# Attention times v with 256-column products over two blocks, and the tail products in two sets around them

## The edit

The chunk products of two blocks that use the same copy of v become one product of 256 columns (8 for a tile in place of 16), whose moving operand is read in runs of 32 columns, in the order head, block, query. A PSUM bank now holds both blocks of one pair of kv heads. The tail products keep their size and number, but run in two sets of 8: one ahead of the chunk products, one behind them, with a wait for the first set between the chunk products and the second set. The copies of y read and write runs of 64 in place of 32.

```diff
-        s_tl, s_ts, s_y = sem("tails_transposed"), sem("tailT_stored"), sem("attended")
+        s_tl, s_ts, s_ta, s_y = sem("tails_transposed"), sem("tailT_stored"), sem("first_tails_attended"), sem("attended")
...
         def y_of(m):
-            return ps[:, B_Y + 2 * m:B_Y + 2 * m + 2, 0:PAIRS * P].rearrange("p n (c q) -> p n c q", c=YC)
+            return ps[:, B_Y + 2 * m:B_Y + 2 * m + 2, 0:4 * 2 * QUARTER].rearrange("p r (h q) -> p r h q", h=REP)
 
         def by_block(yT, T, m):
-            return yT[:, T % 2].rearrange("p c (n q) -> p n c q", n=BLOCKS)[:, 2 * m:2 * m + 2]
+            return yT[:, T % 2, :, 2 * QUARTER * m:2 * QUARTER * (m + 1)].rearrange("p (r h) q -> p r h q", r=PAIRS)
...
-                tailed = [n for n in range(BLOCKS) if slot(T) or n % 2]
-                for p in range(PAIRS):
+                opened = set()
+
+                def bank(p, m, half):
+                    first = (p, m, half) not in opened
+                    opened.add((p, m, half))
+                    return ps[HD * half:HD * half + HD, B_Y + 2 * m + p, 0:4 * 2 * QUARTER].rearrange("d (h i q) -> d h i q", h=REP, i=2), first
+
+                def tail_passes(odd_pair):
                     for n in range(BLOCKS):
+                        if not slot(T) and n % 2 == 0:
+                            continue
                         m, i = divmod(n, 2)
+                        p = odd_pair if i else 1 - odd_pair
+                        keys = slice(QUARTER * n, QUARTER * n + QUARTER)
+                        v = v_own[keys, (T if i else T - 1) % DEEP]
                         for half in range(2):
                             cols = slice(HD * (2 * p + half), HD * (2 * p + half) + HD)
-                            last = nc.tensor.matmul(ps[HD * half:HD * half + HD, B_Y + n, P * p:P * p + P], v_skew[:, T % DEEP, m, cols], pT[:, T % 2, CHUNKS * p + m, i, half],
-                                                    start=p == 0, stop=n not in tailed, skip_group_check=True)
+                            out, first = bank(p, m, half)
+                            last = nc.tensor.matmul(out[:, :, i], v[:, cols], tailT[keys, T % 2, p, half].rearrange("k (h q) -> k h q", h=REP),
+                                                    start=first, stop=False, skip_group_check=True)
+                    return last
+
+                tail_passes(0).then_inc(s_ta, 1)
                 for p in range(PAIRS):
-                    for n in tailed:
-                        keys = slice(QUARTER * n, QUARTER * n + QUARTER)
-                        v = v_own[keys, (T if n % 2 else T - 1) % DEEP]
+                    for m in range(CHUNKS):
+                        probs = pT[:, T % 2, CHUNKS * p + m]
                         for half in range(2):
                             cols = slice(HD * (2 * p + half), HD * (2 * p + half) + HD)
-                            last = nc.tensor.matmul(ps[HD * half:HD * half + HD, B_Y + n, P * p:P * p + P], v[:, cols], tailT[keys, T % 2, p, half],
-                                                    start=False, stop=True, skip_group_check=True)
-                last.then_inc(s_y, 1)
+                            out, first = bank(p, m, half)
+                            nc.tensor.matmul(out, v_skew[:, T % DEEP, m, cols], probs[:, :, half].rearrange("k i (h q) -> k h i q", h=REP),
+                                             start=first, stop=False, skip_group_check=True)
+
+                pe.wait_ge(s_ta, done(T))
+                tail_passes(1).then_inc(s_y, 1)
```

## What the kernel has to compute

```python
def attn(x, wq, wk, wv, wo, q_norm_w, k_norm_w):      # 16 heads, 4 kv heads, HD 64, window 128
    q, k, v = (x @ wq.T), (x @ wk.T), (x @ wv.T)      # reshaped to heads of 64
    q, k = rmsnorm(q, q_norm_w), rmsnorm(k, k_norm_w)
    k, v = jnp.repeat(k, 4, axis=2), jnp.repeat(v, 4, axis=2)
    scores = jnp.einsum('bqhd,bkhd->bhqk', q, k) / 8.0
    mask = (i >= j) & (i - j < 128)
    attn = softmax(jnp.where(mask, scores, -inf))
    y = jnp.einsum('bhqk,bkhd->bqhd', attn, v)        # the product that the change rewrites
    return y @ wo.T
x = x + attn(layernorm(x), ...)                       # x: 32 sequences of 512 x 256, float32
x = x + ffn(layernorm(x), ...)                        # dense 256 x 256 plus 8 gated LoRA experts
```

## The kernel as it stood

| | before |
|---|---|
| time, median of 3 runs | 308.07 us |
| time of the profiled execution | 306.73 us |
| span of its slowest core | 304.9 us |
| TensorE matmul busy | 294.2 us, 96% |
| TensorE weight loads busy | 259.6 us, 85% |
| ScalarE busy | 243.8 us, 80% |
| GpSimd busy | 211.0 us, 69% |
| VectorE busy | 204.0 us, 67% |
| granted TensorE clock | tenths of 9 in every slice; mean 0.999 to 1.0 on all cores |

### Its profile

How to read it: one execution, slowest core, us unless ns; L and a number is a source line. 1 busy time by engine, 2 the same in 40 slices (tenths; PEclk the granted TensorE clock), 3 DMA queues, 4 the chain that set the end, 5 groups by cost and what they waited for, 6 DMA issues and landing times.

```text
span 304.9 us, 9199 instructions; the slowest of 8 cores (303.5 to 304.9 us)
## 1 busy us (share of the span) xinstructions
PE 294.2 (96%) x2914; PEld 259.6 (85%) x2914; DVE 204.0 (67%) x979; ACT 243.8 (80%) x840; POOL 211.0 (69%) x254
## 2 busy tenths in 40 slices
PE   6888999999999999999999999999999999999995
PEld 6766778889898989889898988989898988989984
DVE  5798758576765768576665868577567757675555
ACT  3589999888977888787988788788888978879432
POOL 5097999868869676767968676786867676755300
PEclk9999999999999999999999999999999999999999
DMA  6950000100001020200102021000101010000001
GB/s 141 285 161 17 22 3 3 48 7 17 21 3 54 2 69 4 60 11 9 48 2 71 1 83 44 19 19 3 52 3 54 1 44 14 14 24 19 8 11 53
DMA packets 11567, 11.61 MB, mean 38 GB/s; under 512 B 1664, under 2 KB 10752, under 8 KB 11520
## 3 DMA queue, kind: packets, MB, share of 16 engines
q1 hardware_dynamic: 11520, 11.03, 12.5%
HBM read 5.25 MB, written 2.10 MB: 24 GB/s over the span
## 4 chain that ended last, share of the span: by engine, by line
PE 85%; POOL 5%; issue 2%; DMA 2%; DVE 2%; ACT 1%; SPq 1%; POOLq 0%; ACTq 0%
PE ps L834 15%; PE ps L836 13%; PE ps L835 13%; PE ps L879 11%; PE ps L912 10%; PE ps L888 9%; PE ps L840 8%; PE ps L920 3%; PE ps L897 2%; DMA w_plain<-w_qkv 2%; POOL q_r L281 2%; POOL soft L312 1%; POOL q_raw L288 1%; DVE soft L633 1%; POOL k_r L275 1%
## 5 line engine op out<-in xcount | busy, mean ns | idle before, releaser
L434 ACT ACTIVATE soft<-soft,neg_max 128x160 f32<-128x160 f32 (+4 forms) x256 | 102.5, 411 | 9.6 <-DVE neg_max L633 9.6
L312 POOL TENSOR_TENSOR soft<-soft,rden 128x512 f32<-128x512 f32 x64 | 66.6, 1041 | 34.2 <-DVE rden L640 34.2
L633 DVE CUSTOM_DVE_ANT_0 soft<-ps,mask_band 128x160 f32<-128x160 f32 (+4 forms) x256 | 58.5, 300 | 19.0 <-PE ps L879 19.0
L281 POOL TENSOR_TENSOR q_r<-q_ms,minus_half 128x8 f32<-128x8 f32 x32 | 52.8, 1650 | 5.5 <-DVE q_ms L616 5.5
L434 ACT ACTIVATION_READ_ACCUMULATOR soft<-soft,neg_max 128x1 f32 x256 | 50.8, 198 | 0.0
L445 ACT ACTIVATE w_plain<-ps 128x512 f32<-128x512 f32 x64 | 37.6, 595 | 11.3 <-PE ps L888 11.3
L834 PE MATMUL ps<-wqkv_h,xT_h 128*128 128x512 f32 x96 | 40.9, 426 | 1.1 <-DVE xT_l L584 1.1
L888 PE MATMUL ps<-ident,soft 128*128 128x128 f32 x256 | 38.5, 273 | 0.7 <-POOL soft L312 0.7
L879 PE MATMUL ps<-kT,qT 64*128 64x160 f32 (+4 forms) x512 | 38.1, 297 | 0.7 <-ACT kT L401 0.6
L834 PE MATMUL ps<-wo_h,yT_h 128*128 128x256 f32 x128 | 38.7, 303 | 0.0
L836 PE MATMUL ps<-wqkv_l,xT_h 128*128 128x512 f32 x96 | 37.9, 395 | 0.0
(11 more groups left out here) (101 smaller groups left out, 661.0 us busy)
## 6 DMA issues: line engine op xcount, KB each, us to landing
v_skew<-v_own SPq DMA_DIRECT2D x28, 96.0 KB, 2.1
xs<-x SPq DMA_DIRECT2D x16, 128.0 KB, 2.8
out<-ob SPq DMA_DIRECT2D x16, 128.0 KB, 1.8
w_plain<-w_qkv SPq DMA_DIRECT2D x2, 512.0 KB, 7.7
w_plain<-w_o SPq DMA_DIRECT2D x1, 1024.0 KB, 11.3
v_skew<-v_own SPq DMA_DIRECT2D x28, 32.0 KB, 1.9
w_plain<-w_qkv SPq DMA_DIRECT2D x2, 256.0 KB, 4.2
w_plain<-w_ffn SPq DMA_DIRECT2D x1, 392.0 KB, 8.5
```

Of the source, the lines that this page charges most:

```text
L281: pool.tensor_tensor(q_r[:, T % DEEP, c], q_ms[:, T % DEEP, c], minus_half[:, 0:8], ALU.pow).then_inc(s_qr[n], 1)
L312: pool.tensor_tensor(chunk, chunk, rden[:, T % DEEP, g].unsqueeze(3).to_broadcast([P, 2, 2, P]), ALU.mult).then_inc(s_pn[g], 1)
L434: last = nc.scalar.activation(probs, probs, ACT.Exp, bias=neg_max[:, T % DEEP, g, half, i:i + 1], scale=-1.0, accum_out=den[:, T % DEEP, g ...
L633: last = nc.vector.tensor_tensor_reduce(soft_of(T, g, half)[:, SPAN * i + begin:SPAN * (i + 1)], ps[:, B_S[g][half], 2 * P * i + begin:2 * ...
```

## A guess before measuring

TensorE was taken to set the time; the split's cost less the merge's saving gave plus 0.05 to 0.15 us a tile, times 16, about 0.8 to 2.4 us. Plus 1.7 us was expected: 309.8 us, range 307.0 to 312.0.

## On the chip

New time over old: 1.009, so slower.

| | before | after |
|---|---|---|
| time, median of 9 runs each | 307.19 us | 310.61 us |
| ratio, 95% interval | | 1.009 (1.0068 to 1.0112) |
| time of the profiled execution | 306.73 us | 311.68 us |
| span of its slowest core | 304.9 us | 309.9 us |
| median core span of die 0, die 1 | 304.1, 304.6 us | 306.8, 307.4 us |

The ratio is 2.8 us on 307.19. The median of 310.61 us is over all nine runs, two of which took 328 us with two cores at a mean granted clock of 0.907; every ratio in this document leaves such runs out, and the median of the other seven is 309.58 us. The median core of each die in the two profiled executions says the same as the ratio: 2.7 us more (306.8 less 304.1) and 2.8 us (307.4 less 304.6).

The account below looks back on a forecast made before the run.

Parts of the forecast that it names:

- TensorE sets the time, so what this product gains or loses counts in full, 16 times: TensorE, busy 96% of the span: gains or losses in `attend` count fully, 16 times; copies of y lie off that path.
- Merging two 128-column products saves only the few ns of a step above its stream, 0.03 to 0.05 us a tile: Chunk products: eight fewer steps of twice the length give back perhaps 0.03 to 0.05 us a tile.
- The rival, by which a 128-column product hid a larger cost in its weight loads: Chunk products: hidden weight-load cost, with drain paid once, saves 0.1 us a tile net, 306.4 us; 0.24 for faster by over 0.3%.
- The split adds one change of shape, 0.1 to 0.18 us a tile: Tail products in `attend`: splitting them adds one change of tile shape, costing 0.1 to 0.18 us a tile.
- The prediction's three readings: Shape changes in one `attend`: 0.09 us going in, about 0.14 between chunk and tail products, about 0.18 going out.
- The rival that such a drain is mostly paid once: Shape changes: mostly one drain; with hidden weight-load cost, 0.1 us a tile saved net, 306.4 us; 0.24 for faster by over 0.3%.
- The wait for the first set should find it long finished: Between chunk products and second set of tails: the first set should be long finished when waited for.
- the sum: All terms in `attend`: plus 0.05 to 0.15 us a tile, times 16, about 0.8 to 2.4 us slower.

## Review

### Why the kernel became slower, and where the prediction was right or wrong

**The main cause.** The tail products, which ran in one group, now run in two, ahead of and behind the chunk products. That makes four changes of TensorE's tile shape for each tile of 128 positions in place of three (128 by 128, 32 by 64, 128 by 64, 32 by 64, 128 by 128), on an engine that is busy for 96% of the span and hardly waits for another (its products for 0.6 us in all from 48 to 295 us). With the tails taken apart and nothing else changed the kernel took 310.54 us, a ratio of 1.0096 (1.0064 to 1.0129) to the kernel before; the whole change has 1.009 (1.0068 to 1.0112). In the timeline that split adds 0.19 us to a tile and the merge to 256 columns gives 0.02 to 0.03 back: 0.16 us net. Summed over the 16 tiles of a core, the product grew from 41.4 or 41.5 us to 44.0, by 2.5 us of the measured 2.8.

**"TensorE sets the time, so what this product gains or loses counts in full, 16 times": right.** Over its 16 tiles the product grew by 2.5 us, and the median core's span by 2.7 to 2.8 us. The copies of y kept their length (594 ns before and 598 after on ScalarE, 683 and 683 on VectorE), and TensorE's weight loads for other products waited for them for 1.0 us of the whole span before and 1.1 us after.

**"Merging two 128-column products saves only the few ns of a step above its stream, 0.03 to 0.05 us a tile": right in kind, slightly too large.** The chunk products took 1.90 us of a tile before and 1.88 after, so 0.02 us, 0.3 us in all. With the merge undone and the rest of the change kept the kernel took 310.58 us, 1.008 (1.005 to 1.0109), not to be told from the changed one. A 128-column float32 product for each half was already a step of 0.11 us, for a pair of halves, so there was hardly a fixed part to share. The rival, by which a 128-column product hid a larger cost in its weight loads (306.4 us), did not come: the change took 256 of 2914 loads away and 8.6 us of their busy time, and the stream of the chunk products shrank by no more than the 0.3 us.

**"The split adds one change of shape, 0.1 to 0.18 us a tile": the right mechanism, a term mis-sized.** It added 0.19 us, in two parts that the prediction had not set apart. A change costs 0.14 us in the orders tried: 0.09 us of gap and 0.05 us in a longer first record. This comes from a kernel in the order tails, chunk, tails, chunk, which has the same records and one more change than the kernel with the tails taken apart, and took 2.94 us in place of 2.80 for the product, 313.19 us in all. The other 0.05 us goes with another set of tails: its eight products run side by side but start one after another, the eighth 0.05 us behind the first, and two sets pay for that twice. The prediction's three readings, 0.09 us going in, 0.14 between and 0.18 going out, add up rightly to the 0.41 us of three changes with one set, and their mean is the 0.14 us of a change. But they book the longer first record of the chunk products under the change behind them, and the spread of the tails under the change that follows those. So the three looked like prices between 0.1 and 0.18 us, and the second spread had no term of its own. The rival that such a drain is mostly paid once, however many the changes, was refuted by the same kernel.

**"The wait for the first set should find it long finished": right.** With it (the kernel with the merge undone) and without it (the tails alone taken apart) the chunk products take 1.90 us and the sets 0.40 or 0.41. What keeps it free is the 1.88 us of chunk products between: with both sets behind them and the wait in the middle, the second set begins 0.60 us after the first and the kernel took 313.78 us, 1.0187 (1.0147 to 1.0227). So the order of the change is the better of these two for two sets that have to be kept apart.

**The time.** Forecast were 309.8 us, 1.7 us more than the time before as then measured (308.07); the sum ran from 0.8 to 2.4 us. Measured were 310.61 us, inside the range of 307.0 to 312.0, and a ratio that means 2.8 us, above the top of the sum. That 309.8 us lies near is in part luck, because two errors went opposite ways: the time before was 307.19 us over nine runs, 0.9 us less than the 308.07 it started from, and the slowdown was 1.1 us more than the forecast 1.7. The shortfall lies in two terms: the change of shape with its set at 0.19 in place of at most 0.18 (and taken near 0.14 in the middle), and a gain of 0.02 in place of 0.03 to 0.05. By the timelines the net was 0.16 us a tile, where the sum had at most 0.15 and about 0.11 was expected.

### What to carry to other kernels

On a TensorE that sets the time, count the changes of tile shape in the order of the products, not the products: here one change cost 0.14 us (and 0.19 with a new set of 32-row products), while halving the number of products by doubling their columns gave 0.02 us. Group products of one shape, and merge two only where the steps between starts are clearly longer than their columns stream. If a wait between two sets can't be avoided, other products between them hide it. If those have another shape, that puts a change more into the order; weigh its price (0.19 us here, with the second set) against that of the bare wait (0.39 us here).

### What the runs showed of the hardware that was not expected

- The first record after a change of shape is about 50 ns longer than the rest (323 beside 272 ns for 128 columns, 430 beside 379 for 256), so a change costs 0.14 us where its gap alone shows 0.09. The chunk products after the change, min/median/max ns:

```profile
L937 PE MATMUL ps<-w_plain,v_skew x16: 379/379/430, 165.8 to 167.3; 128*64 128x256 f32 x16
```

- A wait of TensorE for its own products just issued cost 0.39 us a tile, more than twice a change of shape. About 0.13 us of it lies between the modelled end of the last product and the start of the next.
- Eight 32*64 products of float32 run side by side, but start one after another: eight records of 318 ns each covered 0.36 us, so the eighth began about 0.05 us behind the first. A set of eight took 0.40 us, and a set of four, in the first tile of a sequence, 0.37 to 0.38 us. These are the two kinds of set in the timeline after the change:

```profile
45.17 0.45 PE L926 MATMUL ps<-w_plain,v_own 32*64 32x128 f32 x8
45.54 1.95 PE L937 MATMUL ps<-w_plain,v_skew 128*64 128x256 f32 x16
47.42 0.45 PE L926 MATMUL ps<-w_plain,v_own 32*64 32x128 f32 x8
47.80 0.44 PE L840 MATMUL ps<-ident,k_n 128*128 128x128 f32 x2
...
61.24 0.47 PE L926 MATMUL ps<-w_plain,v_own 32*64 32x128 f32 x16
61.65 1.95 PE L937 MATMUL ps<-w_plain,v_skew 128*64 128x256 f32 x16
```

- Reading the moving operand, or writing PSUM, in runs of 32 float32 elements in place of 128 did not slow the products. The chunk products took 1.88 us with the moving operand read so, and 1.90 us with 128 columns and PSUM written so (the changed kernel with its merge undone), against 1.90 before. The Trainium skill, page "PSUM — Partial Sum Buffer", section "Specifications (TRN2)", says that any non-contiguous access pattern slows matmuls significantly; at this length of run the measurement differs for the writes to PSUM.
